# Two blocks of sources in each late-sum operation, two PSUM banks for leftover sums, and first row numbers by VectorE

**Trace summary.** The page is one execution under the profiler, slowest core; times in us unless marked ns, Lnnn a source line. Parts: engine busy times, 40 slices in busy tenths (PEclk is TensorE's granted clock), DMA queues, the critical chain, the costliest instruction groups (busy, mean ns, idle before and its releaser), DMA issues. The chain is left out here.

```text
span 8735.5 us, 174636 instructions
## 1 busy us (share of the span) xinstructions
PE 5362.3 (61%) x49446; PEld 4612.0 (53%) x49446; DVE 5212.7 (60%) x10808; ACT 3710.9 (42%) x7236; POOL 6154.9 (70%) x6475
## 2 busy tenths in 40 slices
PE   4667999889999988889684333333333333333332
PEld 3556777777777777777563333333333333333332
DVE  7767889888888888888793333322333332223333
ACT  4888888888888888888351000000000000000000
POOL 1777777777777777777405777777777777777775
PEclk9888888998888889898696555555555555555555
DMA  5434555555555555555341111111111111111111
GB/s 158 113 106 126 137 140 140 137 137 139 140 139 137 139 139 138 139 137 138 104 137 43 20 20 20 20 20 20 20 20 20 20 20 20 20 20 20 20 20 27
DMA packets 627943, 704.25 MB, mean 81 GB/s; under 512 B 205891, under 2 KB 484571, under 8 KB 627099
## 3 DMA queue, kind: packets, MB, share of 16 engines
q1 hardware_dynamic: 407163, 518.76, 23.1%
q0 software_dynamic: 206848, 162.58, 9.3%
q10 hardware_dynamic: 13728, 20.45, 0.7%
HBM read 585.67 MB, written 115.51 MB: 80 GB/s over the span
## 5 line engine op out<-in xcount | busy, mean ns | idle before, releaser
L2208 POOL DMA_INDIRECT e_rows_of<-h_rows,e_turn_row x3232 | 3049.6, 944 | 1333.6 <-issue 893.7
L876 POOL DMA_INDIRECT sorted_rows<-e_row,e_place x3232 | 3095.2, 958 | 1169.2 <-issue 966.4
L2258 PE MATMUL e_ps_sum<-e_rows_of,e_same 128*128 128x48 f32 x6464 | 1463.5, 414 | 2591.3 <-DMA e_rows_of<-h_rows,e_turn_row 2591.3
L2258 PEld LDWEIGHTS e_ps_sum<-e_rows_of,e_same 128*128 128x128 f32 x6464 | 1408.8, 330 | 2646.0 <-issue 2646.0
L2281 DVE SCALAR_TENSOR_TENSOR agg<-e_ps_sum,in_first,agg 128x48 f32 x404 | 108.0, 267 | 2828.4 <-PE e_ps_sum L2258 2828.4
L2238 ACT ACTIVATE e_turn_row<-row_all 128x8 int32 x400 | 83.4, 208 | 3913.3 <-DMA e_rows_of<-h_rows,e_turn_row 3913.3
L2291 DVE TENSOR_SCALAR e_same<-e_ps_iota,low_all,norm_all 128x128 f32<-128x128 f32 x3232 | 1063.0, 400 | 0.0
L975 PE MATMUL e_ps_emb<-e_back,e_in_node 128*128 128x49 f32 x8400 | 1013.0, 278 | 20.4 <-DVE e_in_node L1054 18.0
L888 ACT ACTIVATE e_ps_gate<-e_ps_gate,e_cw_adapt,cw_all 128x48 f32<-128x48 f32 x3232 | 943.3, 372 | 138.3 <-DVE e_cw_adapt L1041 134.9
L975 PEld LDWEIGHTS e_ps_emb<-e_back,e_in_node 128*128 128x128 f32 x8400 | 980.5, 194 | 25.3 <-issue 25.2
L948 PE MATMUL e_ps_gate<-w2b,silu 113*128 113x96 f32 x3232 | 559.4, 329 | 441.6 <-DVE e_row L1048 408.4
(11 more groups left out here) (209 smaller groups left out, 7248.2 us busy)
## 6 DMA issues: line engine op xcount, KB each, us to landing
e_ids<-ids SPq DMA_DIRECT2D x808, 256.0 KB
e_back<-sorted_rows SPq DMA_DIRECT2D x700, 150.0 KB
e_attr<-in_attr SPq DMA_DIRECT2D x808, 80.0 KB
e_ids<-ids SPq DMA_DIRECT2D x404, 128.0 KB
sorted_rows<-e_row,e_place POOLq DMA_INDIRECT x3232
e_rows_of<-h_rows,e_turn_row POOLq DMA_INDIRECT x3232, 2.4
e_window<-window_rows SPq DMA_DIRECT2D x404, 60.8 KB
h_rows<-s_h ACTq DMA_DIRECT2D x26, 768.0 KB, 3.8
```

The source lines that it names most:

```text
L876: nc.gpsimd.indirect_dma_start(t["sorted_rows"], bass.IndirectOffsetOnAxis(ap=place[tt.u][:, k:k + 1], axis=0), row[:, tt.u, k, :], None). ...
L2208: nc.gpsimd.indirect_dma_start(rows_of[:, s, k, :], None, t["h2"], bass.IndirectOffsetOnAxis(ap=turn_row[s][:, k:k + 1], axis=0)).then_inc ...
L2258: last = pe.matmul(ps_sum[u % 2][:, 0:H], same[:, u % 2, k, :], rows_of[:, u, k, :], start=(k == 0), stop=(k == TILES - 1))
```

**Old kernel.**

- time, median of 3 runs: 8737.74 us (8734.29 to 8741.88)
- the profiled execution's own time: 8737.26 us
- its span: 8735.5 us
- busy: GpSimd / TensorE / VectorE / ScalarE: 70% / 61% / 60% / 42%
- TensorE's granted clock, mean: 0.702

**Computes.**

```
# layer 0
gate = silu(edge_attr @ W1.T + b1) @ W2.T + b2
gate = gate + sum(emb[z[src]] * (emb[z[dst]] @ adaptW.T))
msg  = gate * h[dst] * (cw * mj)[:, None]          # cw: cosine cutoff, mj: node_mult[dst]
agg  = segment_sum(msg, src) / clip(segment_sum(mj, src), 1e-8)
x    = layernorm(x + layernorm(x + agg) * gamma + beta)
# layer 1
h2   = einsum(relu(einsum(x, weight1) + bias1), weight2)     # 8 relations per node
agg  = segment_sum(h2[src, rel_type] * norm, dst)
x    = layernorm(x + relu(agg + bias2))
```

**Patch.** The leftover sums use a second PSUM bank by turns, read the row of node numbers from SBUF instead of PSUM, and add a turn's result after the one-hot matrices of the next are built. In the late stage each load, comparison, split, sum, merge and add takes two blocks; the norm steps stay one to a slice. The four first sets of row numbers of layer 1 are copied by VectorE instead of ScalarE. The table of destinations takes the memory of `low_all`.

```diff
+        ps_sums_behind = [ps_sum, ps_gate[:, TILES * H:TILES * H + PAIR * MW]]
...
-            sums_behind(sums)
+            sums_behind(lambda tt: sums(tt, ps_sums_behind[tt.s]))
...
+            before = []
+
             def late_sum(tt):
-                nodes_of(tt)
-                add(tt.n, tt.b, ps_sum).then_inc(added, 1)
+                nodes_of(tt, c["iota_rowf"][:])
+                if before:
+                    add_behind()
+                before.append(tt)
+
+            def add_behind():
+                tt = before.pop()
+                add(tt.n, tt.b, ps_sums_behind[tt.s]).then_inc(added, 1)
 
             sums_behind(late_sum)
+            add_behind()
...
-        back = sb("back", [P, PARTS, BACKS, SUM_TILES, ROW])
+        back = sb("back", [P, PARTS, BACKS, PAIR, SUM_TILES, ROW])
-        in_node = sb("in_node", [P, 2, P, SUM_TILES], BF16)
+        in_node = sb("in_node", [P, 2, P, PAIR * SUM_TILES], BF16)
...
-            for i in range(BACKS, LATE):
+            for i in range(BACKS, PAIRS_LATE):
                 load(i)
-                if i in (3, 5, 7, 9):
-                    own = slice((i - 3) // 2 * BLOCKS // 4, (i - 1) // 2 * BLOCKS // 4)
+                if i < BACKS + 4:
+                    own = slice((i - BACKS) * BLOCKS // 4, (i - BACKS + 1) * BLOCKS // 4)
                     sp.dma_start(x[:, own, :], t["x"][:, own, :]).then_inc(nodes_in, 16)
...
-                if s < LATE:
-                    sums(s)
+                if s % PAIR == 0 and s < LATE:
+                    sums(s // PAIR)
...
-                v.tensor_scalar(key[:, i % 2, :], back[:, 0, i % BACKS, :, MW], float(b * P), None, ALU.subtract).then_inc(key_ready, 1)
+                v.scalar_tensor_tensor(key[:, i % 2, :, :], back[:, 0, i % BACKS, :, :, MW], float(b * P), first_node[:],
+                                       ALU.subtract, ALU.subtract).then_inc(key_ready, 1)
...
-                    v.wait_ge(added, min(LEFT + (j + 1) * NORM_TILES, LATE))
+                    v.wait_ge(added, min(LEFT + (j + 1) * NORM_TILES, LATE) // PAIR)
...
-            then(v.tensor_copy(nodes[:], c["iota_rowf"][:].unsqueeze(2).broadcast_to([P, P, SUM_TILES])))
+            then(v.tensor_copy(nodes[:], c["iota_rowf"][:].unsqueeze(2).broadcast_to([P, P, PAIR * SUM_TILES])))
             find(0)
             rests(0)
             for s in range(LAST_SLICE):
-                if s + 1 < LATE:
-                    find(s + 1)
-                    rests(s + 1)
-                if s < LATE:
-                    merge(s)
+                if s % PAIR == 0 and s + PAIR < LATE:
+                    find(s // PAIR + 1)
+                    rests(s // PAIR + 1)
+                if s % PAIR == 1 and s < LATE:
+                    merge(s // PAIR)
                 if at(s, 16):
                     norm(at(s, 16)[0], 8)
                 if at(s, 8, 8):
                     norm(*at(s, 8, 8))
-                if s < LATE:
-                    add(s)
+                if s % PAIR == 1 and s < LATE:
+                    add(s // PAIR)
...
         def stage_rows(act):
-            for s in range(SLOTS):
-                act.activation(turn_row[s][:], c["row_all"][:, s, :], ACT.Copy).then_inc(turn_row_ready, 1)
+            act.wait_ge(turn_row_ready, SLOTS)
...
+            for s in range(SLOTS):
+                v.tensor_copy(turn_row[s][:], c["row_all"][:, s, :]).then_inc(turn_row_ready, 1)
             v.memset(c["agg"][:], 0.0).then_inc(zeroed, 1)
```

More of the change, by code:

```diff
@@ L969, in types, with sums @@
                 last.then_inc(z_rows, 1)
-            def sums(tt):
+            def sums(tt, to=ps_sum):
                 wait_in_loop(pe, c, node_ready, tt.n + 1)
@@ L974, in sums @@
                     for k in range(SUM_TILES):
-                        last = pe.matmul(ps_sum[:, h * MW:(h + 1) * MW], in_node[:, tt.s, h, k, :], back[:, tt.u, h, k, 0:MW],
+                        last = pe.matmul(to[:, h * MW:(h + 1) * MW], in_node[:, tt.s, h, k, :], back[:, tt.u, h, k, 0:MW],
                                          start=(k == 0), stop=(k == SUM_TILES - 1))
@@ L1049, in message, with nodes_of @@
                                 ALU.mult).then_inc(msg_ready, 1)
-            def nodes_of(tt):
+            def nodes_of(tt, iota=ps_iota):
                 v.wait_ge(back_in[tt.u], tt.sums4 * (16 * PAIR) + 16 * PAIR)
@@ L1055, in nodes_of @@
                                                   c["first_of"][:, bass.DynSlice(tt.b + h, 1)],
-                                                  ps_iota.unsqueeze(1).broadcast_to([P, SUM_TILES, P]), ALU.subtract, ALU.is_equal)
+                                                  iota.unsqueeze(1).broadcast_to([P, SUM_TILES, P]), ALU.subtract, ALU.is_equal)
                 last.then_inc(node_ready, 1)
@@ L1586, in layer0_sums_and_nodes @@
         LATE = CHUNKS * BINS - BEGUN
+        PAIRS_LATE = LATE // PAIR
         LEFT = LATE - BINS
@@ L1591, in layer0_sums_and_nodes @@
         rel_i = sb("rel_i", COLS, I32)
-        dst_i = sb("dst_i", COLS, I32)
-        back = sb("back", [P, PARTS, BACKS, SUM_TILES, ROW])
-        halves = back[:].bitcast(BF16).rearrange("p r u a (f h) -> p r u a f h", h=2)
-        key = sb("key", [P, 2, SUM_TILES], BF16)
-        nodes = sb("nodes", [P, P, SUM_TILES], BF16)
-        in_node = sb("in_node", [P, 2, P, SUM_TILES], BF16)
-        total = sb("total", [P, MW])
+        dst_i = c["low_all"][:].bitcast(I32)
+        back = sb("back", [P, PARTS, BACKS, PAIR, SUM_TILES, ROW])
+        halves = back[:].bitcast(BF16).rearrange("p r u h a (f x) -> p r u (h a) f x", x=2)
+        rows = back[:].rearrange("p r u h a f -> p r u (h a) f")
+        key = sb("key", [P, 2, PAIR, SUM_TILES], BF16)
+        first_node = sb("first_node", [P, PAIR, SUM_TILES])
+        nodes = sb("nodes", [P, P, PAIR * SUM_TILES], BF16)
+        in_node = sb("in_node", [P, 2, P, PAIR * SUM_TILES], BF16)
+        total = sb("total", [P, PAIR, MW])
         y = sb("y", WIDE)
@@ L1648, in load @@
             def load(i):
-                n = BEGUN + i
                 if i >= BACKS:
@@ L1652, in load @@
                     sp.wait_ge(key_ready, i - BACKS + 1)
-                start = sp.value_load(c["first_row_i"][0:1, n:n + 1], min_val=0, max_val=SORTED_ROWS - CAP)
-                sp.dma_start(back[:, 0, i % BACKS, :, :].rearrange("p a f -> p (a f)"),
-                             t["sorted_rows"][bass.DynSlice(start, CAP), :].rearrange("(p a) f -> p (a f)", p=P)).then_inc(back_in[i % BACKS], 16)
+                for h in range(PAIR):
+                    n = BEGUN + i * PAIR + h
+                    start = sp.value_load(c["first_row_i"][0:1, n:n + 1], min_val=0, max_val=SORTED_ROWS - CAP)
+                    sp.dma_start(back[:, 0, i % BACKS, h, :, :].rearrange("p a f -> p (a f)"),
+                                 t["sorted_rows"][bass.DynSlice(start, CAP), :].rearrange("(p a) f -> p (a f)", p=P)).then_inc(back_in[i % BACKS], 16)
             for i in range(BACKS):
@@ L1664, in transfers @@
                          for n in range(QUARTERS)]
-            for i in range(BACKS, LATE):
+            for i in range(BACKS, PAIRS_LATE):
                 load(i)
-                if i in (3, 5, 7, 9):
-                    own = slice((i - 3) // 2 * BLOCKS // 4, (i - 1) // 2 * BLOCKS // 4)
+                if i < BACKS + 4:
+                    own = slice((i - BACKS) * BLOCKS // 4, (i - BACKS + 1) * BLOCKS // 4)
                     sp.dma_start(x[:, own, :], t["x"][:, own, :]).then_inc(nodes_in, 16)
-                if i % 4 == 0 and i // 4 <= len(tables_in):
-                    dst, whole, n = tables_in[i // 4 - 1]
+                if i % 2 == 0 and 4 <= i // 2 < 4 + len(tables_in):
+                    dst, whole, n = tables_in[i // 2 - 4]
                     own = slice(n * NG // QUARTERS, (n + 1) * NG // QUARTERS)
@@ L1743, in sums @@
                     pe.wait_ge(merged, i - 1)
-                for k in range(SUM_TILES):
-                    last = pe.matmul(ps_sum[i % 2][:, 0:PARTS * MW].rearrange("p (r f) -> p r f", r=PARTS), in_node[:, i % 2, :, k],
-                                     halves[:, :, i % BACKS, k, 0:MW, 1], start=(k == 0), stop=(k == SUM_TILES - 1))
+                for h in range(PAIR):
+                    for k in range(SUM_TILES):
+                        last = pe.matmul(ps_sum[i % 2][:, h * PARTS * MW:(h + 1) * PARTS * MW].rearrange("p (r f) -> p r f", r=PARTS),
+                                         in_node[:, i % 2, :, h * SUM_TILES + k],
+                                         halves[:, :, i % BACKS, h * SUM_TILES + k, 0:MW, 1], start=(k == 0), stop=(k == SUM_TILES - 1))
                 last.then_inc(sum_ready, 1)
@@ L1798, in find @@
             def find(i):
-                b = (BEGUN + i) % BINS
-                v.wait_ge(back_in[i % BACKS], i // BACKS * 16 + 16)
+                b = (BEGUN + i * PAIR) % BINS
```

(22 more changed lines are left out.)

**Predicted.** The prediction took VectorE to bound the late stage, busy 47.69 of 50 us, and summed 8737.7 - 11 (leftover sums) - 34 (paired operations) + 7 (waits for squares) + 3 (stage start) = about 8703 us, range 8686 to 8722.

**After the run.** The kernel needs nearly the same time, 0.29% less.

The changed kernel takes 8709.72 us (median of 8 runs, 8708.43 to 8712.17) against 8736.25 us of the kernel before beside it (8 runs): a ratio of 0.9971, 95% interval 0.9962 to 0.9979, some 26.5 us faster. The profiled execution's span is 8708.0 us, 27.5 us less than before.

| stretch | before, us | after, us | difference |
|---|---|---|---|
| start to the last leftover add | 4290.86 | 4278.83 | -12.0 |
| from there to the late stage's first operation (GpSimd's or VectorE's) | 6.2 | 10.7 | +4.5 |
| late stage, to the start of ScalarE's last conversion | 339.9 | 322.0 | -17.9 |
| from there to the first gather of layer 1 | 14.4 | 12.4 | -2.0 |
| first gather to the end | 4084.1 | 4084.0 | -0.1 |

The account below looks back on a forecast made before the run.

Parts of the forecast that it names:

- Fixed cost of an operation: Late sums on VectorE: some 0.69 of 1.9 us a block is per operation; fifty of 100 saved, 34 us.
- About 7 us given back to waits for ScalarE's squares: Late-stage norms: only the merge between even and odd slice, so VectorE waits some 0.25 us twice in each of 13.
- TensorE would trim the gain by a few us: Late stage: TensorE's work stays the same, its share rises to about 95% and may cost a few us more.
- The way to slower that was named: Late stage: TensorE gaps drop its clock from 1.00 to 0.50, about 8870 us; chance of slower 0.04.
- About 11 us from the leftover sums: Leftover sums: with two PSUM banks TensorE's 2.29 us idle vanishes from five of six turns, about 11 us.
- About 3 us lost at the start of the late stage: Late stage's start: the doubled one-hot constant and the paired first loads cost about 3 us.
- First row numbers, under 1 us: Between late stage and layer 1's gathers: four short operations move from ScalarE to VectorE, under 1 us.

**Why the prediction was right, and where its terms were not.**

The main cause: two blocks to an operation halve VectorE's operations in the late stage, which VectorE bounds (before, it was busy 47.69 of 50 us there and waited for nothing from 4360 to 4550 us). The pairs alone, put into the kernel before, took 16.8 us off 8740.2 us; the leftover sums alone took 8.2 us. The forecast of 8703 us had the right side and the right main cause, but a sum a third too large: 35 us less, where 26.5 us were measured. It counted what an operation costs from start to start; with durations the same sum would have promised some 50 us.

- **Fixed cost of an operation, taken as 0.69 us for the six operations of a block: right.** The six take 3.12 us for a pair and 1.90 us for one block, so 0.68 us a pair is saved, 34 us over fifty pairs; by durations alone (217.5 us of busy time before, 168.9 after) one would have hoped for 49 us. The Trainium skill, "VectorE: DVE Perf Modes", section "The TRN2 errata — SBUF-src ops pay a fixed extra latency per instruction", says that one large tile pays a fixed cost once and many small tiles pay it each time. The trace agrees, with the 0.68 us beside it.
- **About 7 us given back to waits for ScalarE's squares: right in kind, half the size.** It was foreseen that an even slice's centring and an odd slice's reduction now have only the merge between them (a slice is one turn of the stage's loop, with one norm step), 0.25 us each time. In the eleven norms that run beside the sums these waits came to 11.2 us where 5.5 us were counted there: 0.21 us in most, but 1.44 us or more in five. Over the whole stage they are 17.8 us, against 3.9 us before: 13.9 us given back, not 7. That is the larger part of why the stage got 17.9 us shorter and not 34.
- **That TensorE would trim the gain by a few us by being busy 95% of the time: the wrong mechanism.** It was busy 44.24 of 50 us and not short of time; it stood idle. x1, the norm's result, is written in an even slice, behind a whole pair's comparison and split, so TensorE waits 2.4 us in each norm. After five of nine such gaps its granted clock fell from 1.00 to 0.50 (2.4 to 1.2 GHz), eight of its matmuls that followed took 1.83 instead of 1.03 us, ScalarE came 1.2 us later to the squares, and eight slices took 22.8 instead of 21.55 us. The way to slower that was named, a falling clock, did occur, but for some 4 us at a time and not for the stage. With all norm steps one slice later the waits and the falls vanished from 4360 to 4550 us, eight slices took 21.10 us (23.60 before), and the kernel took 8700.05 us against 8740.23 us of the kernel before. With x1 alone written sooner the clock still fell, after idle stretches of 1.7 us elsewhere, but no wait for squares in that stretch was over 0.2 us; new waits for the root took most of the gain. So what is given back hangs on the norm steps' place among the pairs, and a fall adds to it where there is no slack.
- **About 11 us from the leftover sums: the sums gave it, the stage did not get it all.** The forecast tacitly took the end of VectorE's last add for what starts the next stage. The last add came 12.0 us sooner, but the next stage started only 7.5 us sooner: its start had passed to GpSimd's last scatter, 12.66 us after its end, while VectorE's own gap grew from 6.08 to 10.63 us. With the leftover sums alone it was the same, 12.80 and 10.74 us. Of the 4.5 us between, 3.3 us are that scatter itself, which ended that much later in the trace after. With the pairs alone, and so with the leftover sums unchanged, it ended 2.5 us later than before; so this is not shown to come from the change.
- **About 3 us lost at the start of the late stage: less.** To the first norm the stage gained 1.2 us of the 2.7 us that four pairs are worth, so it lost 1.5 us, with 2.79 us of waiting for the node features in it.
- **First row numbers, under 1 us: 2.0 us in the two traces.** A load of ScalarE's function table (1.28 us) no longer lies before the first gather. But the distance from the last conversion to that gather is 12.4 to 14.0 us over three traces with this part and 14.2 to 15.2 us over three without, and no run has this part alone, so its size is known to a microsecond at best.

**What to carry to other kernels.**

Count the gain of wider operations from start to start, not from durations. Before steps of a second pipeline are left one to a slice while the first goes in pairs, see on which parity each hand-over falls: here a shift by one slice is worth 12.7 us of stage time, about half as much as the whole change. And when a stage's last engine gets faster, look which engine ended just before it; that one may set the next start.

**What the runs showed of the hardware that was not expected.**

The granted clock fell to 0.50 after idle stretches of TensorE of 1.7 to 2.4 us in the late stage, and not after each of them: after five of nine stretches of 2.4 us in the changed kernel, and about one of 1.82 us in the kernel before. With the norm steps later (longest idle stretch 1.0 us from 4360 to 4550 us) and with the leftover sums alone (longest 1.3 us) it stayed at 1.00 there. What decides after which gap it falls, no run here shows. The Trainium skill, "TensorE: Matmul & The Clock Gate", section "Part 1: The HAM clock gate", says that the slow clock is the default and that activity releases it; the trace agrees in direction, with 1.00 before the gap and 0.50 soon after it.

ScalarE's function table is loaded 100 times in layer 1 of the changed kernel, once for every four groups:

```profile
L2256 ACT ACT_TABLE_LOAD x100 | 128.3, 1283 | 987.3 <-DMA e_rows_of<-h_rows,e_turn_row 987.3
```

So it is in the two variants of the changed kernel. In the three kernels in which ScalarE still copies the first row numbers ahead of that loop, it is loaded once there and not in the loop. The 100 loads are 128.3 us of work, all off the path: the stretch from the first gather to the end is 4084.1 us before and 4084.0 us after.
